# Layer 0's experts: biases on ScalarE, one product on VectorE, the clamps on GpSimd, and one norm for two

## The chip, the cores and the metric

The kernel runs on one core of one Trainium2 chip. A core has a matrix engine (TensorE, "PE" in the profile, with its weight loads shown apart as "PEld"), VectorE ("DVE"), ScalarE ("ACT"), GpSimd ("POOL") and SyncE ("SP", which here only issues DMAs). The engines run their own instruction streams in order and meet at semaphores. The metric is the device time of one execution in microseconds (us). The kernel before took 299.5 us, the median of three runs (298.97 to 300.48).

## The reference

A two-layer Perceiver over 256 latent rows (8 batches of 32 rows, 128 wide) and a context of 8 x 512 rows. All data are float32. Each block adds to `x`:

```
x = x + xattn0(norm(x), ctx)            # cross attention, 16 heads of 8
x = x + attn0(norm(x))                  # differential self attention
x = x + ffn0(norm(x))                   # 8 experts, top 2, plus a shared expert
x = x + xattn1(ctx, norm(x), mask)      # 16 heads of 64; norms its latents once more
x = x + attn1(norm(x))                  # linear attention
x = x + ffn1(norm(x))                   # 8 experts, hidden 512
```

The two places that the change touches:

```
# ffn0, for each of 9 experts (8 routed, 1 shared)
h = (x @ w1.T + b1) * (x @ w3.T + b3)             # 2 * 128 columns, even and odd ones apart
g = minimum(h[..., ::2], 7);  l = clip(h[..., 1::2], -7, 7)
a = g * sigmoid(1.702 * g) * (l + 1);   y = a @ w2.T + b2
# xattn1: the latents are normed by the block around it, and again inside
n = (x - mean(x)) / sqrt(var(x) + 1e-5)
latents = (n - mean(n)) * rsqrt(var(n) + 1e-5) * g_latent + b_latent
```

## The kernel before

The 256 rows are two tiles of 128 (`t` = 0 and 1). The program is cut into named blocks such as `scores0.3.1`, `hid0.0.4` or `lat.1`; the last numbers of an expert's block are the tile and the expert (0 to 8). Each engine has a table (`PE_ORDER`, `ACT_ORDER`, `DVE_ORDER`, `POOL_ORDER`) that gives the order of its blocks, and the kernel emits each engine's instructions in just that order. Nothing is scheduled at run time: an engine whose next block waits for a semaphore stands still, whatever comes behind. `CHAIN` and `FIRST` only assert that an order is legal. Where a block copies a result out of PSUM (`p0T`, `weight`, `prep` and so on), it stands in the table of ACT or of DVE, and so the tables also share the copies out between the two.

TensorE's results go through a ring of seven PSUM banks (`bank(key)`). TensorE waits until the bank's last user has been copied out (`wait_bank_free`), and the reader waits until it is filled (`wait_filled`). SP issues all loads in one fixed order; the last are the 16 loads of layer 1's expert weights into four slots (`wraw`), each slot reloaded when TensorE has transposed it.

The two tiles are staggered. Tile 0 goes through attention 0, self attention (`dproj`, `dval`, `dscore`, `dsoft`, `dprob`, `daT`, `dpv`, `doT`, `dout`), its experts (`hid0`, `act0`, `y0`) and the latents (`ln.3`, `ln.4`, `lat`), while TensorE fills the gaps with attention 0 of tile 1 and with transposes of weights (`weight.*`). Then comes attention 1 (`lat1`, `scores1`, `p1T`, `av1`), with the experts of tile 1 between its pieces, then the linear block and layer 1's experts.

One expert `hid0.t.i` goes through these steps before the change:

- PE: four products into one PSUM bank, columns 0 to 255 for `w1` and 256 to 511 for `w3` (even and odd rows apart).
- ACT (L808): adds the bias to the `w1` half, two instructions of 128x128, into `hid`; then releases `h_act`.
- DVE (L1207, L1209): `(h3 + b3) * h1` for the even and the odd columns, straight from PSUM into `tmp`; then (L1211) the minimum with 7 for the even columns, which releases `g_ready`.
- POOL (L641): clamps the odd columns, which releases `l_ready`.
- ACT (`act0`, L816): the tanh of the even columns, once `g_ready` is there.
- DVE (`act0`, L1217, L1223): `(l + 1) * g`, and, once the tanh is there, `(tanh + 1)` times that.
- PE: `y0`, and then DVE (`y0`, L1196) adds it to `x`, weighted by the gate.

`hid` and `tmp` have two buffers, used by experts in turn. The latents: `ln.3` (DVE: statistics, L877, L880, L882; POOL: the power -1/2, L552), `ln.4` (DVE writes the normed rows, L885, and takes their statistics; POOL: a power again), `lat` (DVE: L885, L1230, L1231). On PE, `lat` transposes the result.

Of the kernel before, what the change touches and what calls it, by code (L numbers as in the profile page):

```python
# [47 lines left out]
prep.5.0 scores0.2.0 scores0.2.1 scores0.2.2 scores0.2.3 scores0.3.0 scores0.3.1 scores0.3.2 scores0.3.3 prep.5.1
weight.w11T.1 weight.w11T.2 p0T.2.0 p0T.2.1 av0.1.2 av0.1.3 p0T.2.2 weight.w2T.2 prep.5.2 p0T.2.3 prep.6.0
weight.w11T.3 weight.w13T.8 av0.2.0 av0.2.1 av0.2.2 av0.2.3 weight.w11T.4 p0T.3.0 p0T.3.1 weight.w11T.5 p0T.3.2  # L50
prep.6.1 prep.6.2 p0T.3.3 prep.7.0 scores0.4.0 scores0.4.1 scores0.4.2 scores0.4.3 scores0.5.0 scores0.5.1
scores0.5.2 scores0.5.3 av0.3.0 sums0.0 weight.w11T.6 p0T.4.0 p0T.4.1 av0.3.1 av0.3.2 spread0.0 av0.3.3
weight.w11T.7 weight.w12T.0 prep.7.1 weight.woT.0 out0.0 p0T.4.2 p0T.4.3 weight.w12T.1 prep.7.2 av0.4.0 av0.4.1
xT.1.0 scores0.6.0 scores0.6.1 scores0.6.2 scores0.6.3 dproj.0 dval.0 weight.w12T.2 dscore.0 lam_rows p0T.5.0
p0T.5.1 p0T.5.2 p0T.5.3 p0T.6.0 p0T.6.1 av0.4.2 av0.4.3 av0.5.0 av0.5.1 scores0.7.0 scores0.7.1 scores0.7.2
scores0.7.3 daT.0 p0T.6.2 av0.5.2 dpv.0 av0.5.3 av0.6.0 av0.6.1 av0.6.2 xnT.0 p0T.6.3 p0T.7.0 weight.w12T.3 p0T.7.1
p0T.7.2 doT.0 weight.w12T.4 weight.g.0 dout.0 av0.6.3 sums0.1 av0.7.0 av0.7.1 p0T.7.3 xT.2.0 gate0.0 hid0.0.0
hid0.0.1 weight.w12T.5 hid0.0.2 spread0.1 av0.7.2 av0.7.3 xnT.1 hid0.0.3 weight.w12T.6 cwT0.0 hid0.0.4 out0.1
hid0.0.5 y0.0.0 hid0.0.6 y0.0.1 hid0.0.7 xT.1.1 y0.0.2 y0.0.3 hid0.0.8 y0.0.4 dproj.1 y0.0.5 y0.0.6 y0.0.7 dval.1
y0.0.8 dscore.1 lat.0 weight.w12T.7 q1.0.0 q1.0.1 qk.0.0 qk.0.1 qk.0.2 qk.0.3 lat1.0 scores1.0.0 scores1.0.1  # L60
scores1.0.2 scores1.0.3 lat1.1 scores1.1.0 scores1.1.1 scores1.1.2 daT.1 xnT.2 xnT.3 scores1.1.3 p1T.0.0 p1T.0.1
p1T.0.2 p1T.0.3 p1T.0.4 dpv.1 lat1.2 av1.0.0 scores1.2.0 av1.0.1 p1T.1.0 p1T.1.1 scores1.2.1 av1.0.2 scores1.2.2
av1.0.3 scores1.2.3 doT.1 p1T.1.2 p1T.1.3 lat1.3 p1T.1.4 av1.0.4 dout.1 scores1.3.0 av1.1.0 scores1.3.1 xnT.4
scores1.3.2 xT.2.1 scores1.3.3 hid0.1.0 hid0.1.1 gate0.1 p1T.2.0 av1.1.1 hid0.1.2 av1.1.2 p1T.2.1 cwT0.1 hid0.1.3
hid0.1.4 av1.1.3 p1T.2.2 y0.1.0 av1.1.4 hid0.1.5 y0.1.1 p1T.2.3 hid0.1.6 hid0.1.7 p1T.2.4 y0.1.2 y0.1.3 av1.2.0
hid0.1.8 p1T.3.0 av1.2.1 y0.1.4 y0.1.5 p1T.3.1 av1.2.2 p1T.3.2 av1.2.3 p1T.3.3 y0.1.6 y0.1.7 av1.2.4 p1T.3.4 y0.1.8
av1.3.0 av1.3.1 av1.3.2 av1.3.3 av1.3.4 lat.1 xnT.5 q1.1.0 q1.1.1 qk.1.0 qk.1.1 qk.1.2 qk.1.3 oT1.0.0 oT1.0.1 lat1.4
# [15 lines left out]
scores0.3.2 scores0.3.3 p0T.2.0 p0T.2.1 p0T.2.2 weight.w13T.8 weight.w11T.3 weight.w11T.4 p0T.3.1 weight.w11T.5
p0T.3.3 prep.7.0 scores0.4.0 scores0.4.1 scores0.4.2 scores0.4.3 scores0.5.0 scores0.5.1 scores0.5.2 sums0.0
weight.w11T.6 scores0.5.3 weight.w11T.7 prep.7.1 weight.w12T.0 p0T.4.3 xT.1.0 weight.w12T.1 scores0.6.0 scores0.6.1
scores0.6.2 dproj.0 scores0.6.3 p0T.5.1 p0T.5.0 dsoft.0.0 dsoft.0.1 p0T.6.0 p0T.5.3 p0T.5.2 daT.0 scores0.7.0
scores0.7.1 dpv.0 scores0.7.2 scores0.7.3 xnT.0 p0T.6.3 p0T.7.0 weight.w12T.3 p0T.7.1 doT.0 xT.2.0 gate0.0 hid0.0.0
sums0.1 hid0.0.1 act0.0.0 weight.w12T.5 hid0.0.2 act0.0.1 xnT.1 hid0.0.3 weight.w12T.6 hid0.0.4 act0.0.2 cwT0.0
hid0.0.5 act0.0.3 hid0.0.6 xT.1.1 act0.0.4 act0.0.5 hid0.0.7 hid0.0.8 act0.0.6 act0.0.7 dproj.1 act0.0.8 lat.0
weight.w12T.7 q1.0.0 q1.0.1 dsoft.1.0 qk.0.0 dsoft.1.1 qk.0.1 qk.0.2 qk.0.3 scores1.0.0 scores1.0.1 scores1.0.2  # L90
scores1.0.3 scores1.1.0 scores1.1.1 daT.1 scores1.1.2 xnT.3 scores1.1.3 p1T.0.0 dpv.1 p1T.0.1 p1T.0.4 scores1.2.0
scores1.2.1 p1T.1.0 p1T.1.1 doT.1 scores1.2.2 p1T.1.3 scores1.2.3 p1T.1.2 yT.0 scores1.3.0 p1T.1.4 xT.2.1 xnT.4
# [1657 lines left out]
```

## Time and profile before

| what | value |
|---|---|
| median of three runs | 299.5 us |
| profiled execution | 297.7 us |
| its span, first to last instruction | 296.0 us |
| mean granted TensorE clock | 0.983 of full speed |
| busy: PE, DVE, ACT, POOL | 269.1, 208.0, 141.9, 97.4 us |
| instructions in the span | 5954 |

The page gives, for each engine, the time in which it was busy in the span; the rest it waited. PE is the busiest with 91% of the span, so the time to look for is the 27 us in which PE is idle, and the stretches in which its clock is at the lower of two levels. The idle time of another engine costs nothing unless PE waits behind it.

### The profile page before, as it was taken

The numbers are of one execution on the slowest core, as the hardware profiler recorded it, in microseconds if no ns is written. First come the engines' busy times: TensorE is split into PE (matmuls) and PEld (weight loads), VectorE is DVE, ScalarE is ACT, GpSimd is POOL, SyncE is SP. The second block draws the span as 40 slices with busy tenths as digits, with TensorE's granted clock in tenths as the row PEclk, the third lists the DMA queues.
The fourth block names the chain that finished last, engine by engine and source line by source line (L and its number), as shares of the span: only waits on it lengthen the run. The fifth ranks groups of instructions, "written<-read, shape, count | busy, mean of one in ns | idle before, by whom it ended". The sixth has DMA issues, their size and how long they took to land.

```text
span 296.0 us, 5954 instructions
## 1 busy us (share of the span) xinstructions
PE 269.1 (91%) x2067; PEld 198.1 (67%) x2067; DVE 208.0 (70%) x617; ACT 141.9 (48%) x370; POOL 97.4 (33%) x164
## 2 busy tenths in 40 slices
...
GB/s 182 352 281 101 328 151 72 109 36 103 19 24 2 39 0 2 1 0 2 0 2 0 2 2 0 0 2 1 2 0 0 1 2 0 2 0 3 9 0 11
DMA packets 15092, 13.65 MB, mean 46 GB/s; under 512 B 1910, under 2 KB 12632, under 8 KB 14936
## 3 DMA queue, kind: packets, MB, share of 16 engines
...
q10 hardware_dynamic: 22, 0.00, 0.0%
...
## 4 chain that ended last, share of the span: by engine, by line
PE 59%; DVE 16%; SPq 9%; issue 6%; ACT 5%; DMA 2%; POOL 2%; DVEq 0%; ACTq 0%; POOLq 0%
PE banks L1293 47%; PE banks L1298 12%; SPq L467 9%; ACT big L730 3%; DMA wkv<-in_L_xattn_Wkv 2%; DVE x_sb L1196 2%; DVE tmp L1207 1%; DVE tmp L1217 1%; POOL big L631 1%; DVE xln L885 1%; POOL rstd L552 1%; DVE nmax L998 1%; DVE kblk L1058 1%; ACT k0T L666 1%; DVE tmp L1211 1%
## 5 line engine op out<-in xcount | busy, mean ns | idle before, releaser
L1298 PE MATMUL banks<-ident,big 128*128 128x128 f32 (+1 forms) x288 | 39.9, 276 | 0.9 <-DVE sc L1123 0.6
L1298 PEld LDWEIGHTS banks<-ident,big 128*128 128x128 f32 (+1 forms) x288 | 32.2, 137 | 11.9 <-issue 9.9
L631 POOL TENSOR_SCALAR big<-big,rinv 128x544 f32<-128x544 f32 x32 | 22.6, 727 | 49.0 <-DVE rinv L993 49.0
L730 ACT ACTIVATE big<-big,nmax 128x544 f32<-128x544 f32 x32 | 23.8, 746 | 30.3 <-DVE nmax L1017 30.2
L552 POOL TENSOR_TENSOR rstd<-rstd,minus_half 128x1 f32<-128x1 f32 (+2 forms) x21 | 15.5, 738 | 64.9 <-DVE rstd L882 62.2
L666 ACT ACTIVATE pT<-banks 128x512 f32<-128x512 f32 (+2 forms) x48 | 26.5, 578 | 19.1 <-PE banks L1298 17.6
L1293 PE MATMUL banks<-pT,ctx_sb 128*128 128x512 f32 x64 | 31.4, 597 | 0.3 <-DVE v L1047 0.3
L1017 DVE CUSTOM_DVE_ANT_0 big<-banks,negmask,nlat 128x512 f32<-128x512 f32 x32 | 23.5, 747 | 7.3 <-PE banks L1293 6.7
L730 ACT ACTIVATE big<-banks,nmax 128x512 f32<-128x512 f32 x32 | 21.7, 689 | 6.3 <-DVE nmax L998 6.3
L872 DVE COPY pT<-banks 128x512 f32<-128x512 f32 (+1 forms) x26 | 17.5, 684 | 8.2 <-PE banks L1298 7.7
L998 DVE TENSOR_REDUCE nmax<-banks 128x1 f32<-128x512 f32 x32 | 20.0, 680 | 1.8 <-PE banks L1293 1.8
L1293 PEld LDWEIGHTS banks<-xT,w13T 128*128 128x128 f32 x144 | 17.5, 192 | 2.6 <-issue 1.1
L1293 PE MATMUL banks<-xT,w13T 128*128 128x128 f32 x144 | 19.0, 278 | 0.0
L845 ACT ACTIVATE hid<-banks,cols 128x128 f32<-128x128 f32 x44 | 12.5, 368 | 11.6 <-PE banks L1293 11.6
L1293 PE MATMUL banks<-w12T,hid 128*128 128x128 f32 x128 | 16.9, 277 | 0.7 <-ACT cwT L666 0.4
L1293 PE MATMUL banks<-k0T,qblk 32*128 32x512 f32 x64 | 14.7, 629 | 2.5 <-ACT big L730 1.6
L1293 PE MATMUL banks<-xT,w11T 128*128 128x128 f32 x128 | 16.9, 279 | 0.0
L1293 PEld LDWEIGHTS banks<-w12T,hid 128*128 128x128 f32 x128 | 15.4, 192 | 1.9 <-issue 0.8
L1293 PEld LDWEIGHTS banks<-pT,ctx_sb 128*128 128x128 f32 x64 | 11.0, 191 | 8.4 <-issue 8.1
L1293 PEld LDWEIGHTS banks<-xT,w11T 128*128 128x128 f32 x128 | 15.3, 192 | 1.1 <-issue 0.9
L641 POOL TENSOR_SCALAR tmp<-tmp 128x128 f32<-128x128 f32 x18 | 6.1, 337 | 30.2 <-DVE tmp L1209 30.0
L1293 PE MATMUL banks<-ctxT,k0T 128*128 128x512 f32 x32 | 15.7, 598 | 0.0
...
## 6 DMA issues: line engine op xcount, KB each, us to landing
...
```

The lines of the kernel that those rows point to most:

```text
L467: sp.dma_start(dst, src).then_inc(loaded, 16)
L552: return nc.gpsimd.tensor_tensor(dst, src, minus_half[:, 0:src.shape[1]], ALU.pow)
L631: nc.gpsimd.tensor_scalar(t, t, rinv[:, k:k + 1], 1.0, ALU.mult, ALU.mult).then_inc(p_ready, 1)
L641: nc.gpsimd.tensor_scalar(tmp[:, k % 2, 1, :], tmp[:, k % 2, 1, :], 7.0, -7.0, ALU.min, ALU.max).then_inc(l_ready, 1)
L666: copied(nc.scalar.activation(dst, src, ACT.Copy), key)
L730: return nc.scalar.activation(dst, src, ACT.Exp, bias=nmax[:, k:k + 1], scale=scale, accum_out=rsum[:, k:k + 1])
L845: ins = nc.scalar.activation(hid[:, e % 2, k, :], bank(key)[:, P * k:P * k + P], ACT.Relu, bias=cols[:, 22 + KH * e + k:23 + KH * e + k])
L872: copied(nc.vector.tensor_copy(dst, src), key)
L998: nc.vector.tensor_reduce(nmax[:, k:k + 1], bank(("scores0", b, g)), AX, ALU.max, negate=True).then_inc(s_max, 1)
L1017: copied(nc.vector.tensor_tensor_reduce(out=big[:, (b % 2) * G + g, 0:S], in0=bank(key), in1=negmask[:, b, :], scale=-1.0, scalar=nlat[:, ...
L1293: return nc.tensor.matmul(dst, lhsT, rhs, start=start, stop=stop, tile_position=at)
L1298: return nc.tensor.transpose(dst, src, ident[0:k, 0:k])
```

## The change

For each of the 18 expert passes (9 experts, 2 tiles):

- ACT now adds both biases: four instructions of 128x128 instead of two, `h1 + b1` into `hid` and `h3 + b3` into `tmp`. They free the PSUM bank. From the third expert on, ACT first waits until DVE has multiplied (`g_ready`) and finished (`a_ready`) the expert two before, since `tmp` is now written by ACT.
- DVE does one product of 128x256, both operands in SBUF, in the place of two from PSUM and the minimum.
- POOL does both clamps, two instructions of 128x128, after DVE's product.
- The tanh on ACT and both steps of `act0` on DVE now wait for POOL (`l_ready`).

`ln.4` is gone: since the variance of the normed rows is v / (v + eps), both norms together are `(x - mean) / sqrt(v * (1 + eps) + eps^2)`, and `ln.3` computes that with other constants in the same instruction. `lat` then reads `x` itself.

All four order tables are new, from the first line to the last, and with them the share of the copies out between ACT and DVE.

```
@@ ACT @@
-                h1 = bank(("hid0", t, i))[:, 0:2 * P].rearrange("p (r t) -> p r t", r=2)
+                    act.wait_ge(g_ready, k - 2)
+                    act.wait_ge(a_ready, k - 2)
+                h = bank(key).rearrange("p (w r t) -> p w r t", w=2, r=2)
                 for r in range(2):
-                    ins = nc.scalar.activation(hid[:, k % 2, r, :], h1[:, r, :], ACT.Identity, bias=bcol[:, r, e:e + 1])
-                ins.then_inc(h_act, 1)
+                    nc.scalar.activation(hid[:, k % 2, r, :], h[:, 0, r, :], ACT.Identity, bias=bcol[:, r, e:e + 1])
+                for r in range(2):
+                    ins = nc.scalar.activation(tmp[:, k % 2, r, :], h[:, 1, r, :], ACT.Identity, bias=bcol[:, r, NE0 + e:NE0 + e + 1])
+                copied(ins, key)
             def act0(t, i):
-                act.wait_ge(g_ready, k)
+                act.wait_ge(l_ready, k)
@@ DVE @@
-                step(nc.vector.scalar_tensor_tensor(tmp[:, k % 2, 0, :], h3[:, 0, :], ..., hid[:, k % 2, 0, :], ALU.add, ALU.mult))
-                copied(nc.vector.scalar_tensor_tensor(tmp[:, k % 2, 1, :], h3[:, 1, :], ..., hid[:, k % 2, 1, :], ALU.add, ALU.mult), ("hid0", t, i))
-                nc.vector.tensor_scalar(tmp[:, k % 2, 0, :], tmp[:, k % 2, 0, :], 7.0, None, ALU.min).then_inc(g_ready, 1)
+                wait_copied(dve, ("hid0", t, i))
+                nc.vector.tensor_tensor(tmp[:, k % 2, 0:2, :], tmp[:, k % 2, 0:2, :], hid[:, k % 2, 0:2, :], ALU.mult).then_inc(g_ready, 1)
@@ POOL @@
-                wait_copied(pool, ("hid0", t, i))
+                pool.wait_ge(g_ready, k)
+                nc.gpsimd.tensor_scalar(tmp[:, k % 2, 0, :], tmp[:, k % 2, 0, :], 7.0, 1.0, ALU.min, ALU.mult)
                 nc.gpsimd.tensor_scalar(tmp[:, k % 2, 1, :], tmp[:, k % 2, 1, :], 7.0, -7.0, ALU.min, ALU.max).then_inc(l_ready, 1)
@@ DVE, the norms @@
+                if twice:
+                    return nc.vector.tensor_scalar(dst, var, 1.0 + LN_EPS, LN_EPS * LN_EPS, ALU.mult, ALU.add)
-                step(normalised(lat[:, t, :], xln[:, t, :], 34 + t))
+                step(normalised(lat[:, t, :], x_sb[:, t, :], 34 + t))
@@ the order tables, two lines of DVE's @@
-...
-act0.0.1 hid0.0.3 out0.1 ln.1.1 act0.0.2 hid0.0.4 xT.1.1 act0.0.3 hid0.0.5 y0.0.0 y0.0.1 act0.0.4 y0.0.2 hid0.0.6
+xT.2.0 gate0.0 best0.0 hid0.0.0 act0.0.0 hid0.0.1 spread0.1 act0.0.1 hid0.0.2 heads0.1 hid0.0.3 act0.0.2 y0.0.0
+...
```

Three places in the orders. The first is DVE among the experts of tile 0, before the change: blocks `hid0.0.2` (`tmp<-banks,bcol,hid` and the minimum), `act0.0.1`, `hid0.0.3`.

```order
L1207 SCALAR_TENSOR_TENSOR tmp<-banks,bcol,hid 128x128
L1209 SCALAR_TENSOR_TENSOR tmp<-banks,bcol,hid 128x128
L1211 TENSOR_SCALAR tmp<-tmp 128x128
L1217 SCALAR_TENSOR_TENSOR tmp<-tmp 128x128
L1223 SCALAR_TENSOR_TENSOR hid<-hid,tmp 128x128
L1207 SCALAR_TENSOR_TENSOR tmp<-banks,bcol,hid 128x128
L1209 SCALAR_TENSOR_TENSOR tmp<-banks,bcol,hid 128x128
L1211 TENSOR_SCALAR tmp<-tmp 128x128
```

And DVE now, in the same stretch (line numbers are those of the changed kernel): `hid0.0.3` is the product `tmp<-tmp,hid`, then come `act0.0.2`, `y0.0.0`, `y0.0.1`, `hid0.0.4`, `act0.0.3`.

```order
L1205 TENSOR_TENSOR tmp<-tmp,hid 128x256
L1210 SCALAR_TENSOR_TENSOR tmp<-tmp 128x128
L1216 SCALAR_TENSOR_TENSOR hid<-hid,tmp 128x128
L1197 TENSOR_TENSOR x_sb<-banks,x_sb 128x128
L1199 SCALAR_TENSOR_TENSOR x_sb<-banks,cw,x_sb 128x128
L1205 TENSOR_TENSOR tmp<-tmp,hid 128x256
L1210 SCALAR_TENSOR_TENSOR tmp<-tmp 128x128
L1216 SCALAR_TENSOR_TENSOR hid<-hid,tmp 128x128
```

Three instructions of an expert have become one, and an expert's own `act0` now often stands close behind its product.

The second is POOL where tile 0's experts end, before: the last clamps, the two powers of `ln.3.0` and `ln.4.0`, then `norm1.0` and `norm1.1` (`big<-big,rinv`), and only then a context product (`ctx_sb<-ctx_sb,bcast`).

```order
L641 TENSOR_SCALAR tmp<-tmp 128x128 x5
L552 TENSOR_TENSOR rstd<-rstd,minus_half 128x1 x2
L631 TENSOR_SCALAR big<-big,rinv 128x544 x8
L614 TENSOR_TENSOR ctx_sb<-ctx_sb,bcast 128x512
L552 TENSOR_TENSOR small<-small,minus_half 128x16
```

POOL now, from the last clamps of tile 0:

```order
L641 TENSOR_SCALAR tmp<-tmp 128x128
L642 TENSOR_SCALAR tmp<-tmp 128x128
L552 TENSOR_TENSOR rstd<-rstd,minus_half 128x1
L614 TENSOR_TENSOR ctx_sb<-ctx_sb,bcast 128x512
L631 TENSOR_SCALAR big<-big,rinv 128x544 x4
L616 TENSOR_TENSOR ctx_sb<-ctx_sb,bcast 128x512
```

One power is left, and the context product `cnorm.7.1` (L614) has moved to just behind it.

The third is PE around the first transpose that needs the `wkv` load, before:

```order
L1293 MATMUL banks<-lowr,w12T 128x64 x2
L1298 MATMUL banks<-ident,w11T 128x128 x4
L1298 MATMUL banks<-ident,big 128x128 x4
L1298 MATMUL banks<-ident,w11T 128x128 x4
L1298 MATMUL banks<-ident,big 128x128 x4
L1293 MATMUL banks<-ctxT,w0T 128x512
L1298 MATMUL banks<-ident,big 128x128 x4
L1293 MATMUL banks<-pT,v 32x128 x12
L1298 MATMUL banks<-ident,wkv 128x128 x4
```

And now:

```order
L1291 MATMUL banks<-ident,wraw 128x128 x4
L1286 MATMUL banks<-k0T,qblk 128x512 x8
L1286 MATMUL banks<-pT,v 32x128 x12
L1286 MATMUL banks<-ctxT,w0T 128x512
L1286 MATMUL banks<-w0T,ctxT 128x128 x4
L1291 MATMUL banks<-ident,big 128x128 x4
L1291 MATMUL banks<-ident,wkv 128x128 x4
```

The `wkv` transposes have moved behind the first `wraw` transposes (`weight.w11T.0`) and the eight score products of batches 2 and 3.

## Rows read from the trace of the kernel before

**Rows 1.** Windows: us, busy PE, PEld, DVE, ACT, POOL (instructions), clock, DMA
```profile
0.00:103.50 103.50, 89.47 (x841) 65.28 (x841) 79.80 (x214) 57.02 (x134) 56.93 (x99) 0.98 0.41 129
...
103.50:126.81 23.31, 19.15 (x182) 16.95 (x181) 21.41 (x76) 10.89 (x37) 3.64 (x10) 1.00 0.00 1
126.81:131.02 4.21, 0.70 (x33) 0.47 (x33) 2.60 (x12) 0.00 (x0) 1.10 (x2) 0.82 0.00 0
139.99:296.00 156.01, 151.96 (x961) 108.04 (x961) 95.96 (x301) 68.79 (x189) 35.70 (x53) 1.00 0.01 2
```

**Rows 2.** Waits of PE: engine, tile, line waited for: us in total, times, longest
```profile
PE banks L1298 <- DVE lat L1231: 3.3, 1, 3.3
PE banks L1293 <- DVE tmp L1209: 3.2, 5, 0.9
...
PE banks L1298 <- DVE xln L885: 1.6, 2, 1.1
PE banks L1298 <- DMA wkv<-in_L_xattn_Wkv: 1.6, 1, 1.6
...
PE banks L1298 <- DVE kblk L1145: 1.5, 1, 1.5
```

**Rows 3.** Windows again: the expert stages of tile 0 and of tile 1
```profile
106.41:126.81 20.40, 16.24 (x157) 14.04 (x155) 19.29 (x64) 9.14 (x30) 3.64 (x10) 1.00 0.00 1
170.79:195.44 24.65, 23.76 (x154) 17.87 (x153) 19.87 (x72) 15.18 (x47) 7.21 (x14) 1.00 0.00 1
```

**Rows 4.** DVE's groups by shape: count, busy us, mean ns, idle before
```profile
L1209 DVE SCALAR_TENSOR_TENSOR tmp<-banks,bcol,hid 128x128 f32<-128x128 f32 x18 | 6.3, 351 | 0.6
...
L1207 DVE SCALAR_TENSOR_TENSOR tmp<-banks,bcol,hid 128x128 f32<-128x128 f32 x18 | 6.2, 347 | 0.9 <-ACT hid L808 0.8
...
L1211 DVE TENSOR_SCALAR tmp<-tmp 128x128 f32<-128x128 f32 x18 | 4.0, 222 | 0.0
...
L1145 DVE TENSOR_TENSOR kblk<-sc 128x256 f32<-128x256 f32 x4 | 1.7, 424 | 0.1
```

**Rows 5.** Two lines by themselves: ns min/median/max, first and last start in us
```profile
L641 POOL TENSOR_SCALAR tmp<-tmp x18: 294/294/404, 107.2 to 191.9; 128x128 f32<-128x128 f32 x18
...
L1223 DVE SCALAR_TENSOR_TENSOR hid<-hid,tmp x18: 291/292/1328, 109.1 to 193.2; 128x128 f32<-128x128 f32 x18
```

**Rows 6.** Timeline (start us, length us): ACT's pair of biases; DVE, tile 0's latents
```profile
113.61 0.63 ACT L808 ACTIVATE hid<-banks,bcol 128x128 f32<-128x128 f32 x2 [0.47 <-PE banks L1293]
...
128.22 0.35 DVE L885 TENSOR_SCALAR xln<-x_sb,mv,rstd 128x128 f32<-128x128 f32 x1 [0.67 <-POOL rstd L552]
...
129.96 0.35 DVE L885 TENSOR_SCALAR lat<-xln,mv,rstd 128x128 f32<-128x128 f32 x1 [0.66 <-POOL rstd L552]
...
130.88 1.28 DVE L1111 TENSOR_TENSOR vblk<-banks,maskv 128x512 f32<-128x512 f32 x2
```

**Rows 7.** Timeline of DVE and POOL at 73.5 us
```profile
73.54 1.27 DVE L885 TENSOR_SCALAR xln<-x_sb,mv,rstd 128x128 f32<-128x128 f32 x1 [0.73 <-POOL rstd L552]
...
73.46 1.26 POOL L616 TENSOR_TENSOR ctx_sb<-ctx_sb,bcast 128x512 f32<-128x512 f32 x1
```

**Rows 8.** Timeline of PE, the 16 products of `q1` in tile 0 and in tile 1
```profile
132.14 3.62 PE L1293 MATMUL banks<-latT,wq 128*128 128x128 f32 x16
...
200.79 2.05 PE L1293 MATMUL banks<-latT,wq 128*128 128x128 f32 x16
```

**Rows 9.** Timeline of DVE: copies out ahead of `ln.1.0` and of `dout.0`
```profile
71.51 0.69 DVE L872 COPY pT<-banks 128x512 f32<-128x512 f32 x1 [0.17 <-PE banks L1298]
...
99.77 0.69 DVE L872 COPY w12T<-banks 128x512 f32<-128x512 f32 x1
```

**Rows 10.** The `wraw` loads: issue on SP; first transpose (in us); times to landing
```profile
29.86 18.91 SPq L467 DMA_DIRECT2D wraw<-in_L_ffn_w  x7
...
L1298 PE MATMUL banks<-ident,wraw x24: 272/273/327, 41.5 to 56.2; 128*128 128x128 f32 x24
...
DMA to landing us min/median/max: 2.3/2.8/8.9
```

More of the change, by code:

```diff
@@ L48 @@
[L48 to L67, printed above, removed]
@@ new lines @@
+prep.6.0 p0T.2.3 p0T.3.0 weight.w11T.3 av0.2.1 av0.2.2 av0.2.3 av0.3.0 prep.6.1 weight.w11T.4 weight.w11T.5 p0T.3.1
+prep.6.2 p0T.3.2 p0T.3.3 prep.7.0 scores0.4.0 scores0.4.1 scores0.4.2 scores0.4.3 scores0.5.0 scores0.5.1
+scores0.5.2 scores0.5.3 spread0.0 weight.woT.0 p0T.4.0 av0.3.1 av0.3.2 av0.3.3 prep.7.1 prep.7.2 weight.w11T.6
+weight.w11T.7 weight.w2T.2 av0.4.0 p0T.4.1 out0.0 weight.w12T.0 p0T.4.2 weight.w12T.1 p0T.4.3 weight.w12T.2 xT.1.0
+scores0.6.0 scores0.6.1 scores0.6.2 scores0.6.3 lam_rows av0.4.1 dproj.0 dval.0 dscore.0 p0T.5.0 p0T.5.1 p0T.5.2
@@ new lines @@
+p0T.5.3 av0.4.2 av0.4.3 av0.5.0 av0.5.1 p0T.6.0 p0T.6.1 scores0.7.0 scores0.7.1 scores0.7.2 scores0.7.3 daT.0
+p0T.6.2 av0.5.2 dpv.0 av0.5.3 av0.6.0 av0.6.1 weight.g.0 p0T.6.3 av0.6.2 p0T.7.0 p0T.7.1 weight.w12T.3 p0T.7.2 doT.0
+p0T.7.3 dout.0 sums0.1 av0.6.3 xnT.0 weight.w12T.4 av0.7.0 av0.7.1 xT.2.0 gate0.0 hid0.0.0 hid0.0.1 hid0.0.2
+spread0.1 hid0.0.3 weight.w12T.5 cwT0.0 av0.7.2 av0.7.3 hid0.0.4 y0.0.0 hid0.0.5 y0.0.1 hid0.0.6 hid0.0.7 out0.1
+y0.0.2 y0.0.3 weight.w12T.6 hid0.0.8 xT.1.1 xnT.1 y0.0.4 y0.0.5 dproj.1 y0.0.6 y0.0.7 dval.1 y0.0.8 dscore.1 lat.0
@@ L83 @@
[L83 to L92, printed above, removed]
```

167 lines of the change are left out of this document (86 added, 81 removed).

## The prediction

> **What bounds the kernel now.** I read the table of windows first. PE is busy for 152.0 of the 156.0 us after 140 us, so there only PE's own work counts, about the same before and after. Before that it is not: PE idles 14.0 us up to 103.5, 4.2 us in tile 0's expert stage, and 3.5 of 4.2 us while the latents are normed [rows 1]. The list of PE's waits says on what: on the latents (3.3 us, once), on a DVE instruction of the experts (3.2 us in five waits), on the normed rows of `xT` (1.6), on the `wkv` load (1.6), on the softmax of self attention (`kblk`, 1.5) [rows 2]. Then the windows of the expert stages. In tile 0 DVE is busy for 19.3 of 20.4 us and ACT for 9.1: DVE sets the pace, 2.27 us an expert. In tile 1 PE is busy for 23.8 of 24.7 us: attention 1 fills the gaps, and the experts' pace is hidden [rows 3]. So the change can act at three places: the waits before 103.5 us, which only the new orders touch; tile 0's experts; and the latents behind them.
>
> **Tile 0's experts: the product and the clamps.** DVE loses 0.347 + 0.351 + 0.222 us and gains one product of 128x256, for which the nearest row, a 128x256 product from SBUF, has 0.424 [rows 4]: 0.50 us less, 4.5 us over nine experts. If DVE's load were all, the stage would shrink by that. But the path of one expert grows. Four biases on ACT are two pairs of 0.63 us [rows 6], 1.25; the product 0.42; two clamps on POOL of 0.29, 0.59; `l + 1` on DVE 0.29, with the tanh on ACT beside it; the last product 0.29 [rows 4, 5]. With some 0.06 us for each of five handoffs (an estimate: the 1.74 us between the two norms in rows 6 hold five instructions and such gaps) that is 3.15 us (2.84 and 0.30), and only then may ACT begin the expert two further on, since it now writes `tmp`. Two buffers allow one expert per 1.6 us at best, less than 2.27; but the engines run in order, and now each stands in its own queue waiting for POOL. Behind DVE's `act0` stand the next product, `spread0.1`, `heads0.1`, `dproj.1` and the `y0` sums; behind ACT's tanh stand the next biases, for which PE's banks wait.
>
> I walked the new orders by hand with these durations, from the first product at 106.4. The last step of `act0` ends at 108.4, 110.3, 113.8, 116.1, 117.0, 120.4, 123.2, 124.9 and 127.2 for the nine experts. The large steps are where DVE does `heads0.1` (three instructions) between two products, and where ACT has its tanh ahead of the next biases. The last `y0` sum ends at 129.2, against 126.8 before. Of these 2.4 us, 1.28 are not lost: `dval.1` (`vblk`, two copies) has moved from behind the latents [rows 6] to ahead of the last sums. An expert then takes 2.4 us in place of 2.27: DVE is relieved, and the stage is no shorter. I take +2.4; the bounds are -2.7 (DVE's load alone, -4.0 for what is not overlapped already, +1.28) and +6 (2.8 us an expert).
>
> **The latents.** Without `ln.4` the stretch from the first normed write to the second falls away, 1.74 us [rows 6], on a path on which PE waits. But in POOL's new order the context product `cnorm.7.1` stands right behind the one power that is left. The trace has that neighbourhood: at 73.46 us POOL begins such a product, and the DVE instruction of the same form as the one that norms the latents, 0.08 us later, takes 1.27 us in place of 0.35 [rows 6, 7]; one of the steps of `act0` took 1.33 in place of 0.29 [rows 5]. So 0.92 us come back; the bounds are 0 (POOL starts late enough) and 1.4. The Trainium skill (GPSIMD Engine Reference, Key points) says that GpSimd shares its SBUF interfaces with VectorE and contends with instructions in a 2-port mode or with two SBUF inputs. The trace agrees with the 1.27 us. The rule speaks against the new product too: the old ones took one operand from PSUM, the new one takes both from SBUF, and POOL's clamps double beside it; held for both clamps it would cost 9 x 0.59 = 5.3 us in the stage, as much as rival 2. By the row a clamp grows from 0.294 to 0.404 at most [rows 5], some 0.1 us an expert, which I leave inside the bounds of the stage.
>
> **The clock.** Behind the wait for the latents PE ran at the lower of its levels: the 16 products of `q1` took 3.62 us in tile 0 and 2.05 in tile 1 [rows 8], and the window of the wait has a mean granted clock of 0.82 [rows 1]. By the walk PE idles 2 to 3 us there again, so I take no gain; the bounds are 0 and -1.6. `xnT.2` now stands in the gap behind `qk.0.3`, where PE waits for copies: -0.5, bounds -0.5 and 0.
>
> **The orders before 103.5 us.** The same blocks stand between the same milestones of PE, so what changes is the waits. `wkv` moves behind the first `wraw` transposes and the eight score products, so its 1.6 us go [rows 2]. What is late next is `wraw`, issued at 29.9 and landed at the latest 8.9 us later, at 38.8 [rows 10]; its first transpose came at 41.5 [rows 10] and, with some 2 us less of work and waits ahead of it, moves to about 39. Ahead of `ln.1.0` and ahead of `dout.0`'s addition DVE made a copy of 0.69 us on the very path that PE waits for [rows 9]; both have moved to elsewhere: -0.7 (PE's longest wait on `xln` is 1.1 [rows 2]) and -0.4. The copy of `w12T.2` ahead of the softmax is now ACT's, and that of `lam_rows` comes earlier: -0.3 of the 1.5 us on `kblk`. That is -3.0. Waits that the new order makes itself can't be seen in this trace: the bounds are -5 (a third of the 14 us) and +1.
>
> **The rest.** Tile 1's stage has 0.9 us of idle PE [rows 3], of which I take 0.4 as gained: an expert may take 2.7 us there before PE notices. The second norm of tile 1 lies under PE's attention. Bounds -0.9 and +1.5. The tail after layer 1's experts is as it was.
>
> **The sum.** -3.0 + 2.4 - 1.74 + 0.92 - 0.5 - 0.4 = -2.3 us on the profiled execution's 297.7 (span 296.0). The median of the runs is 1.8 us above the profiled one; on it, 299.5 - 2.3 = 297.2 us.
>
> **The rivals.**
>
> 1. DVE's load decides and the path of one expert overlaps. For it: DVE is busy for 95% of that stage, and 1.6 us an expert are possible. Against: the waits for POOL stand in line in DVE and ACT. Then the experts give -2.7 and not +2.4, tile 1 the whole 0.9, and PE's wait is so short that the clock stays up (-1.6): -3.0 - 2.7 - 1.74 + 0.92 - 0.5 - 0.9 - 1.6 = -9.5, 290.0 us.
> 2. The slower side: the serial path through POOL sets the pace, with little overlap. The place is ACT, which holds the next biases behind a tanh that waits for POOL. At 2.8 us an expert tile 0 costs +6.0 in place of +2.4 and tile 1 +0.5 in place of -0.4, since its 24.7 us no longer hide nine experts: +2.2, 301.7 us. It decides from about 2.65 us an expert, where the sum is zero; without any overlap, 3.15 us an expert, it is about 308.
> 3. The waits before 103.5 us only move to the next load or copy. For it: DVE is busy there for 79.8 of 103.5 us [rows 1]. Then the first term is 0, and the time 300.2 us.
>
> **How the numbers follow.** My forecast has 0.45, rival 1 0.25, rival 2 0.20, rival 3 0.10. About 0.5% (1.5 us) is what a measurement of this kernel can tell from no change. The forecast's own range is 294.5 to 299; three parts in ten of it lie within 0.5% of 299.5, and nearly all the rest below, so faster has 0.45 x 0.65 + 0.25 = 0.54. Slower takes most of rival 2 and some of rival 3: 0.23; no change the other 0.23. For eight times in ten the range runs from 290.5, close to rival 1, to 302.5, just past rival 2.
>
> **What would show it.** The experts: from the first 128x256 product to the last `y0` sum of tile 0 near 22.8 us, with DVE busy for clearly less than before and its idle time ended by POOL or by ACT's tanh; near 17.7 us speaks for rival 1, over 25 for rival 2. The latents: one power between `y0` and `lat`, and the norm of `lat` at about 1.3 us beside L614; 0.35 would refute it. No wait for `wkv`, and PE at the first expert's products near 100.5 where it was at 103.5 [rows 1]; if it is there no earlier, rival 3. The products of `q1` in tile 0 near 3.6 us; near 2.1 the clock stayed up. What would make it wrong: a new wait of over 2 us before 100 us, or a pace in tile 1 that PE sees.

## The result and the profile after

The changed kernel takes 303.2 us (median of 4 runs, 300.97 to 304.13), the kernel before 299.2 in runs beside them: a ratio of 1.0128, with a 95% interval from 1.0076 to 1.0180. It is slower, where the forecast was 297.2 us. The profiled execution has a span of 302.1 us (296.0 before) and a mean granted clock of 0.960 (0.983 before).

I cut both spans at the same four events: PE's first product of tile 0's experts, the end of the last `y0` sum of tile 0, PE's transpose of `lat`, the end (before: 103.55, 126.81, 131.02 and 296.0 us). The windows after (span, busy PE, PEld, DVE, ACT, POOL, clock, DMA share, GB/s), for [rows 1]; the third line begins at DVE's first 128x256 product, for [rows 3]:

```profile
0.00:105.93 105.93, 92.97 (x841) 67.77 (x842) 78.93 (x210) 60.28 (x139) 56.06 (x99) 0.95 0.41 126
105.93:134.21 28.28, 22.79 (x214) 19.60 (x213) 19.33 (x59) 15.79 (x55) 9.26 (x19) 0.88 0.00 1
108.78:134.21 25.43, 19.94 (x189) 16.87 (x188) 17.40 (x48) 13.76 (x48) 9.26 (x19) 0.87 0.00 1
134.21:137.61 3.40, 0.08 (x7) 0.00 (x0) 2.55 (x8) 0.00 (x0) 1.79 (x2) 0.71 0.00 0
137.61:302.10 164.49, 159.47 (x1014) 115.12 (x1014) 94.27 (x285) 81.19 (x225) 40.18 (x60) 0.99 0.01 2
```

| stretch | before, us | after, us | difference | forecast |
|---|---|---|---|---|
| to the first expert product | 103.55 | 105.93 | +2.4 | -3.0 |
| experts of tile 0, to the last sum | 23.26 | 28.28 | +5.0 | +2.4 |
| to the transpose of `lat` | 4.21 | 3.40 | -0.8 | -0.8 |
| the rest | 164.98 | 164.49 | -0.5 | -0.9 |

Two stretches carry all of the loss. PE is idle for 26.8 us of the span, as before; it is busy 6.2 us longer with the same instructions, because more of them ran at the lower clock level. Up to the first expert product it is idle for 13.0 us in place of 14.0, and busy for 93.0 in place of 89.5.

**The experts.** POOL's groups (count, busy us, mean ns, idle before) and DVE's and ACT's waits for it, for [rows 4, 5]:

```profile
L641 POOL TENSOR_SCALAR tmp<-tmp 128x128 f32<-128x128 f32 x18 | 12.0, 666 | 29.0 <-DVE tmp L1205 28.6
L642 POOL TENSOR_SCALAR tmp<-tmp 128x128 f32<-128x128 f32 x18 | 5.7, 317 | 1.1
...
L1205 DVE TENSOR_TENSOR tmp<-tmp,hid 128x256 f32<-128x256 f32 x18 | 7.5, 422 | 5.1 <-ACT tmp L813 4.9
L1210 DVE SCALAR_TENSOR_TENSOR tmp<-tmp 128x128 f32<-128x128 f32 x18 | 5.4, 301 | 6.0 <-POOL tmp L642 5.9
L819 ACT ACTIVATE hid<-tmp 128x128 f32<-128x128 f32 x18 | 5.6, 314 | 8.5 <-POOL tmp L642 8.5
```

The clamp that was there before (a minimum, then a maximum; now L642) still has a mean of 0.32 us. The new one (L641: a minimum with 7, then a multiplication by 1) has the same shape and a mean of 0.67, with a median of 0.64 us. DVE, busy for 19.3 of 20.4 us before, is now busy for 17.4 of 25.4, and what it waits for is POOL (L1210) and ACT's biases (L1205), while ACT's tanh waits 8.5 us for POOL.

**Ahead of the experts.** PE's waits, for [rows 2]:

```profile
PE banks L1291 <- DVE lat L1224: 3.3, 1, 3.3
...
PE banks L1286 <- ACT w12T L667: 1.5, 1, 1.5
...
PE banks L1291 <- DVE kblk L1148: 1.3, 1, 1.3
...
PE banks L1291 <- DMA wraw<-in_L_ffn_w: 0.4, 1, 0.4
```

The `wkv` wait is gone and `wraw` costs 0.4, as forecast. But there is a wait of 1.5 us for a copy of `w12T` on ACT. PE's timeline shows where (start, length, and in brackets the wait), first after and then before, where the same product waited 0.47 us for another copy; ACT's timeline after shows what held the copy:

```profile
76.01 0.43 PE L1286 MATMUL banks<-pT,v 128*32 128x128 f32 x8
77.97 2.05 PE L1286 MATMUL banks<-xT,ws 128*128 128x128 f32 x8 [1.53 <-ACT w12T L667]
79.81 2.52 PE L1286 MATMUL banks<-ws,sc 128*128 128x256 f32 x8
```

```profile
76.77 1.13 PE L1293 MATMUL banks<-xT,ws 128*128 128x128 f32 x8 [0.47 <-ACT w12T L666]
77.73 1.89 PE L1293 MATMUL banks<-ws,sc 128*128 128x256 f32 x8
```

```profile
76.56 0.69 ACT L731 ACTIVATE big<-banks,nmax 128x512 f32<-128x512 f32 x1 [0.93 <-DVE nmax L1005]
77.14 0.19 ACT L731 ACTIVATION_READ_ACCUMULATOR big<-banks,nmax 128x1 f32 x1
77.23 0.59 ACT L667 ACTIVATE w12T<-banks 128x512 f32<-128x512 f32 x1
```

`dproj.0` wants the bank in which `weight.w12T.2` lies. ACT's new order copies that block behind `scores0.6.0`, which waits for DVE's row maximum. So PE stands still, and the products behind the wait (L1286, `xT,ws` and `ws,sc`) take 2.05 and 2.52 us, where the same ones took 1.13 and 1.89 before. Four windows show the clock (0.53 is nearly all of the stretch at the lower level); the second and third lie around this wait, the last in the experts' stage:

```profile
64.00:68.00 4.00, 4.00 (x33) 2.49 (x33) 3.55 (x6) 2.64 (x8) 0.00 (x0) 0.57 0.02 4
74.40:77.80 3.40, 2.04 (x19) 1.11 (x19) 2.49 (x6) 2.12 (x6) 3.22 (x6) 0.98 0.34 104
77.80:81.30 3.50, 3.33 (x13) 3.08 (x14) 1.89 (x3) 2.30 (x8) 0.88 (x3) 0.53 0.00 0
125.60:132.50 6.90, 6.32 (x23) 5.61 (x22) 4.59 (x12) 2.19 (x8) 1.45 (x4) 0.52 0.00 0
```

The first of them lies ahead of the wait: PE is at the lower level from 64 to 68 us too, where the kernel before has 1.00. No experiment below is aimed at that stretch.

**The latents.** The norm of `lat` beside the context product, and `q1`, for [rows 6 to 8]:

```profile
135.64 1.27 DVE L892 TENSOR_SCALAR lat<-x_sb,mv,rstd 128x128 f32<-128x128 f32 x1 [0.68 <-POOL rstd L552]
```

```profile
135.57 1.26 POOL L614 TENSOR_TENSOR ctx_sb<-ctx_sb,bcast 128x512 f32<-128x512 f32 x1
```

```profile
138.74 3.62 PE L1286 MATMUL banks<-latT,wq 128*128 128x128 f32 x16
```

### The profile page after: what moved, and what is told of

Read it like the earlier page. It is cut to its first block, busy times and chain, and to the rows that moved or that the text cites. A ratio compares the mean times of both kernels' runs of the same rounds, so it can differ in the third digit from the quotient of the medians.

```text
span 302.1 us, 5915 instructions
## 1 busy us (share of the span) xinstructions
PE 275.3 (91%) x2067; PEld 202.5 (67%) x2067; DVE 195.1 (65%) x560; ACT 157.3 (52%) x419; POOL 107.3 (36%) x180
## 4 chain that ended last, share of the span: by engine, by line
PE 60%; DVE 15%; SPq 9%; issue 4%; ACT 4%; POOL 4%; DMA 3%; DVEq 0%; ACTq 0%; POOLq 0%
PE banks L1286 48%; PE banks L1291 12%; SPq L467 9%; DMA wraw<-in_L_ffn_w 3%; DVE nmax L1005 3%; POOL tmp L641 2%; POOL big L631 1%; DVE tmp L1205 1%; ACT big L731 1%; POOL tmp L642 1%; ACT k0T L667 1%; DVE kblk L1065 1%; ACT hid L811 1%; DVE x_sb L1199 1%; DVE hid L1216 1%
## 5 line engine op out<-in xcount | busy, mean ns | idle before, releaser
L631 POOL TENSOR_SCALAR big<-big,rinv 128x544 f32<-128x544 f32 x32 | 22.8, 731 | 52.4 <-DVE rinv L1000 52.3
L667 ACT ACTIVATE pT<-banks 128x512 f32<-128x512 f32 (+2 forms) x49 | 27.5, 580 | 20.9 <-PE banks L1291 18.8
L552 POOL TENSOR_TENSOR rstd<-rstd,minus_half 128x1 f32<-128x1 f32 (+2 forms) x19 | 14.4, 759 | 63.7 <-DVE rstd L889 55.4
L1286 PE MATMUL banks<-pT,ctx_sb 128*128 128x512 f32 x64 | 31.5, 594 | 0.8 <-DVE v L1054 0.8
L848 ACT ACTIVATE hid<-banks,cols 128x128 f32<-128x128 f32 x52 | 14.7, 370 | 14.6 <-PE banks L1286 14.6
L641 POOL TENSOR_SCALAR tmp<-tmp 128x128 f32<-128x128 f32 x18 | 12.0, 666 | 29.0 <-DVE tmp L1205 28.6
L875 DVE COPY pT<-banks 128x512 f32<-128x512 f32 (+1 forms) x25 | 16.7, 682 | 4.5 <-PE banks L1291 4.2
L1286 PEld LDWEIGHTS banks<-xT,w13T 128*128 128x128 f32 x144 | 17.6, 192 | 2.9 <-issue 2.3
L1286 PE MATMUL banks<-xT,w13T 128*128 128x128 f32 x144 | 18.7, 278 | 0.0
L1286 PE MATMUL banks<-w12T,hid 128*128 128x128 f32 x128 | 17.1, 278 | 0.5 <-DVE hid L1258 0.3
L1286 PEld LDWEIGHTS banks<-w12T,hid 128*128 128x128 f32 x128 | 15.6, 192 | 2.3 <-issue 1.3
L1286 PE MATMUL banks<-xT,w11T 128*128 128x128 f32 x128 | 16.6, 276 | 0.0
L1286 PEld LDWEIGHTS banks<-xT,w11T 128*128 128x128 f32 x128 | 15.4, 192 | 1.2 <-issue 1.2
L1199 DVE SCALAR_TENSOR_TENSOR x_sb<-banks,cw,x_sb 128x128 f32<-128x128 f32 x32 | 11.1, 348 | 7.8 <-PE banks L1286 7.4
L1286 PE MATMUL banks<-k0T,qblk 32*128 32x512 f32 x64 | 13.8, 634 | 2.5 <-ACT big L731 1.1
L1286 PEld LDWEIGHTS banks<-pT,ctx_sb 128*128 128x128 f32 x64 | 10.8, 191 | 7.6 <-issue 7.4
```

The lines of the kernel that those rows point to most:

```text
L552: return nc.gpsimd.tensor_tensor(dst, src, minus_half[:, 0:src.shape[1]], ALU.pow)
L631: nc.gpsimd.tensor_scalar(t, t, rinv[:, k:k + 1], 1.0, ALU.mult, ALU.mult).then_inc(p_ready, 1)
L641: nc.gpsimd.tensor_scalar(tmp[:, k % 2, 0, :], tmp[:, k % 2, 0, :], 7.0, 1.0, ALU.min, ALU.mult)
L667: copied(nc.scalar.activation(dst, src, ACT.Copy), key)
L848: ins = nc.scalar.activation(hid[:, e % 2, k, :], bank(key)[:, P * k:P * k + P], ACT.Relu, bias=cols[:, 22 + KH * e + k:23 + KH * e + k])
L875: copied(nc.vector.tensor_copy(dst, src), key)
```

## The experiments

Each ratio is to the kernel before, in runs on the same chip, with its 95% interval. The changed kernel has 1.0128. Where an edit exchanges whole tables or functions, its fence names them in short. Theory A, at the start: the path through POOL, made longer by the slow clamp, is the loss. Theory B: the new orders are the loss.

**The clamp alone.**

```
-nc.gpsimd.tensor_scalar(tmp[:, k % 2, 0, :], tmp[:, k % 2, 0, :], 7.0, 1.0, ALU.min, ALU.mult)
+nc.gpsimd.tensor_scalar(tmp[:, k % 2, 0, :], tmp[:, k % 2, 0, :], 7.0, NEG, ALU.min, ALU.max)
```

> The changed kernel with one thing altered: the clamp of the even columns on POOL is a minimum with 7 and a maximum with -2^127 (which changes nothing) in place of a minimum and a multiplication by 1. Theory A (the path through POOL paces tile 0's experts, and the multiplying clamp at 0.64 us in place of 0.29 made it longer): L641 falls to 0.29 us, tile 0's expert stage from 28.3 us to about 25 (9 x 0.35 = 3.1 us), the time to 298.5 to 300.5 us. Theory B (the new orders cost the time, whatever the clamp takes): L641 falls, the stage stays over 27 us and the time over 302.

Measured: 1.0039 [1.0004, 1.0073], 299.97 us. L641 by itself (ns min/median/max), and the stage:

```profile
L641 POOL TENSOR_SCALAR tmp<-tmp x18: 292/293/402, 111.5 to 197.2; 128x128 f32<-128x128 f32 x18
```

```profile
108.16:132.58 24.42, 20.18 (x214) 17.21 (x213) 18.87 (x59) 15.39 (x55) 5.82 (x19) 1.00 0.00 1
```

The stage is 3.9 us shorter: about 9 x 0.35 = 3.1 us if every clamp lay on its path; and PE no longer drops to the lower clock in it (1.00, where it was 0.88), to which I put the rest. A was right on the clamp, but 0.4% stays.

**The norm alone, and the two crossings of code and orders.** The first is the kernel before with `ln.3`, `lat` and the constants of the change; the second the changed functions in the old tables; the third the old `hid0` and `act0` in the new tables.

```
-y0.0.8 ln.3.0 ln.4.0 lat.0
+y0.0.8 ln.3.0 lat.0
```

> The kernel before with the merged norm alone, in its own orders without ln.4. Theory A: the 1.74 us between the two norms go from PE's wait for lat, and nothing else changes: 297.0 to 298.0 us (ratio to before 0.993 to 0.996). Theory B says the same. A rival: PE's shorter wait keeps the clock up, q1 takes 2.1 us in place of 3.6, and it is 295.5 to 296.5.

```
-PE_ORDER, ACT_ORDER, DVE_ORDER, POOL_ORDER = new
+PE_ORDER, ACT_ORDER, DVE_ORDER, POOL_ORDER = old, without ln.4
-hid0.0.4 act0.0.2 cwT0.0 hid0.0.5 act0.0.3 hid0.0.6 xT.1.1 act0.0.4 act0.0.5 hid0.0.7 hid0.0.8 act0.0.6
+act0.0.2 cwT0.0 hid0.0.4 act0.0.3 hid0.0.5 act0.0.4 hid0.0.6 xT.1.1 act0.0.5 hid0.0.7 act0.0.6 hid0.0.8
```

> The changed kernel's experts and merged norm in the orders of the kernel before (without ln.4; in ACT's order of tile 0 act0.0.2, act0.0.3, act0.0.4 and act0.0.6 and cwT0.0 stand ahead of the biases that wait for them, as the new waits demand). Theory A: the stage of tile 0 is as long as in the changed kernel, over 26 us, and the time 301 to 306. Theory B: with the old orders the time is at or under that of the kernel before, 296 to 299.

```
-h_act, hid0, act0 = new
+h_act, hid0, act0 = old
-best0.1 scores1.3.3 xnT.4 hid0.1.2 hid0.1.3
+best0.1 hid0.1.2 scores1.3.3 xnT.4 hid0.1.3
```

> The experts as they were before (bias and product in one on DVE, minimum on DVE, one clamp on POOL) with the merged norm, in the new orders (hid0.1.2 two blocks earlier in DVE's order, as the old way of freeing the bank demands). Theory A: the stage of tile 0 is again near 20 to 22 us, latents and the rest as in the changed kernel, the time 295 to 298. Theory B: over 301.

Measured: the norm alone 0.9908 [0.9874, 0.9941], 295.35 us, the best so far and 2.7 us under the kernel before, where both theories had 1.74. In its profile the stretch to the transpose of `lat` takes 2.46 us in place of 4.21, as expected, and `q1` still 3.60, against the rival; 1.0 us more is gained behind it, which nobody expected. New code (with the slow clamp) in old orders 1.0412 [1.0369, 1.0455], 311.14 us; old code in new orders 1.0253 [1.0201, 1.0305], 305.41 us. A's times are too low in both (301 to 306 and 295 to 298); B is right on the second (over 301) and wrong on the first (296 to 299). Both crossings are worse than the changed kernel, so neither theory can be read from them, and I take it that an order belongs to its code. With the old code in the new orders PE waits for DVE to free the experts' banks, which ACT frees earlier in the new code:

```profile
PE banks L1299 <- DVE tmp L1210: 5.1, 4, 1.9
```

So I cut the tables across instead, at tile 0's first gate, up to which PE has done the same blocks in both (`xnT.0` and `sums0.1`, which ACT's two tables have on different sides of it, follow).

**New orders ahead of the experts only, and old ones ahead only.**

```
-order[e] = old[e]
+order[e] = new[e][:gate0_0] + old[e][gate0_0:]
```

> The kernel of e2_norm_only (old experts, merged norm) with the new orders up to the first gate of tile 0 (gate0.0 on PE and ACT, best0.0 on DVE, the first expert on POOL) and the old ones from there on. Theory C (the forecast's step: the new orders save waits ahead of the experts): PE's idle time ahead of the first expert falls by about 3 us and the time to 292 to 293.5 us. Theory D (they save 1 us of idle time or less, and bring one or two more stretches at the lower clock): 295 to 298 us, with the first expert's products on PE at 104 us or later.

```
-order[e] = new[e]
+order[e] = old[e][:gate0_0] + new[e][gate0_0:]
```

> The kernel of e1_min_max (new experts with the clamp by minimum and maximum, merged norm) with the old orders up to the same point and the new ones from there on. Theory D: one to three us faster than e1_min_max's 300.0: 297 to 299, with the expert stage again near 24.4 us. Theory C: one to three us slower, 301 to 303.

Measured: 1.0064 [1.0036, 1.0092], 300.16 us, and 0.9972 [0.9945, 0.9999], 297.24 us. With the two kernels above this is a square:

| | old experts, old orders | new experts (quick clamp), new orders |
|---|---|---|
| old orders ahead | 0.9908 | 0.9972 |
| new orders ahead | 1.0064 | 1.0039 |

The new orders ahead cost 1.6% in one column and 0.7% in the other. C falls: what I had counted as a gain of 3.0 us is a loss, by the ratios some 4.7 and 2.0 us. D has the direction in both, but the first loss is larger than it said (300.16, for 295 to 298). The windows up to the first expert product, of the norm alone, of new orders ahead and of old orders ahead:

```profile
0.00:103.34 103.34, 91.07 (x842) 66.72 (x842) 80.21 (x214) 56.86 (x134) 56.72 (x99) 0.97 0.43 129
```

```profile
0.00:106.81 106.81, 93.04 (x841) 67.89 (x842) 77.96 (x210) 60.24 (x139) 56.03 (x99) 0.95 0.40 125
```

```profile
0.00:103.71 103.71, 89.69 (x841) 65.58 (x842) 78.30 (x214) 56.92 (x134) 56.84 (x99) 0.98 0.43 128
```

With the new orders ahead PE is busy 2.0 and 3.4 us longer than in the two others, with the same instructions, that is at a lower clock; it is idle 1.5 us longer than in the first and 0.3 shorter than in the other (12.3, 13.8 and 14.0 us). One profile alone would not show it: the new code in old orders, which has the old orders ahead too, reached its first expert product only at 107.26 us, with 93.85 us busy at a clock of 0.94. The many runs decide, by their times and by their clocks: the median of the mean granted clock is 0.983 and 0.981 in the two kernels with the old orders ahead, and 0.960 and 0.964 in the two with the new ones.

**Keeping PE's clock up by dummy work.**

```
+for _ in range({("xT", 1, 0): 5, ("daT", 0): 8, ("xT", 2, 0): 5, ("lat", 0): 10}.get(key, 0)):
+    tr(bank(key)[:, 0:P], ident[:])
```

> The kernel of e2_norm_only with transposes of the identity on PE, into the bank that is to be filled next, ahead of four waits of tile 0 (5 ahead of xT.1.0, 8 ahead of daT.0, 5 ahead of xT.2.0, 10 ahead of lat.0); they compute nothing that is used. Theory E (after its waits PE runs at the lower clock, and that is what these waits cost most): the stretches at 0.5 behind the waits go, q1 takes 2.1 us in place of 3.6, and the time falls by 2 to 4 us, to 291.5 to 293.5. Rival: the dummy work stands in the way of the real one and the clock falls all the same: 295 to 297.

Measured: 0.9979 [0.9949, 1.0009], 297.08 us, against 0.9908 without. Theory E falls as a way to gain; the time is just past the rival's 297. PE's timeline behind the latents, with the dummy transposes and (second fence) without:

```profile
127.37 1.31 PE L1299 MATMUL banks<-ident 128*128 128x128 f32 x10
129.00 0.33 PE L1299 MATMUL banks<-ident,lat 128*128 128x128 f32 x1 [0.32 <-DVE lat L1232]
...
129.69 2.05 PE L1294 MATMUL banks<-latT,wq 128*128 128x128 f32 x16
131.68 3.41 PE L1294 MATMUL banks<-oT,wkT 64*128 64x128 f32 x32
136.93 1.05 PE L1294 MATMUL banks<-latT,k0T 128*128 128x32 f32 x8 [1.84 <-ACT k0T L667]
137.81 4.52 PE L1294 MATMUL banks<-ctxT,k0T 128*128 128x512 f32 x6
```

```profile
129.93 3.60 PE L1294 MATMUL banks<-latT,wq 128*128 128x128 f32 x16
133.46 2.86 PE L1294 MATMUL banks<-oT,wkT 64*128 64x128 f32 x32
137.52 1.05 PE L1294 MATMUL banks<-latT,k0T 128*128 128x32 f32 x8 [1.20 <-ACT k0T L667]
138.40 3.68 PE L1294 MATMUL banks<-ctxT,k0T 128*128 128x512 f32 x8
```

The clock stayed up through `q1`: 2.05 us in place of 3.60. PE then came early to the next copy and waited 1.84 us in place of 1.20, and the lower clock followed on the wide products: six took 4.52 us, where eight took 3.68. The clock as a whole did not fall, against the rival (a mean granted clock of 0.988 in the median of the runs, 0.983 without); the low stretch came at another place.

**The context product later; the copy of `w12T.2` earlier.**

```
-ln.3.0 cnorm.7.1 norm1.0 cnorm.7.2
+ln.3.0 norm1.0 cnorm.7.1 cnorm.7.2
```

> The kernel of e1_min_max with cnorm.7.1 on POOL behind norm1.0 in place of directly behind the power of ln.3.0. The forecast's term: the norm of lat takes 0.35 us in place of 1.28, the stretch from the last sum to lat's transpose 2.5 us in place of 3.4, the time 0.9 us less than e1_min_max (300.0): about 299.1. Rival: the 0.9 us are lost again, since PE behind lat waits for something else: 300.0.

> The kernel of e6_old_orders_ahead (old orders ahead, new experts with the clamp by minimum and maximum) with cnorm.7.1 behind norm1.0. The two gains add up: 0.9 us less than e6_old_orders_ahead's ratio of 0.997, so 0.994, near e2_norm_only's 0.991 and not under it, since the expert stage is 1 us longer. Rival: without the longer path the new experts are the better ones: under 0.989.

```
-weight.w12T.1 xT.1.0 scores0.6.0 weight.w12T.2 scores0.6.1
+weight.w12T.1 weight.w12T.2 xT.1.0 scores0.6.0 scores0.6.1
```

> The changed kernel with one block moved: ACT's copy weight.w12T.2 ahead of xT.1.0 and scores0.6.0 in place of behind scores0.6.0. Theory D (the new orders ahead cost time because this copy holds the bank that PE wants for dproj.0: PE waits 1.53 us at 76.4, and the products behind it run at the lower clock): that wait goes, the products of dproj.0 and dval.0 take 3.0 us in place of 4.3, and the time falls by 1.5 to 3 us, a ratio to before of 1.003 to 1.008 where the changed kernel has 1.013. Rival: PE only waits at the softmax of self attention instead (kblk, 1.3 us now): ratio 1.011 to 1.015.

> The kernel of e5_new_orders_ahead (new orders ahead, old experts, merged norm) with weight.w12T.2 on ACT ahead of xT.1.0. Theory D: most of the 1.6% that the new orders ahead cost goes: ratio 0.993 to 1.000 in place of 1.006. Rival: the low clock ahead comes from elsewhere in the new orders: ratio 1.003 to 1.007.

The second and the fourth of these stand on the kernels with old and with new orders ahead. Measured: the product later 1.0014 [0.9982, 1.0045] against 1.0039, and 0.9930 [0.9904, 0.9956] against 0.9972. Each pair of intervals overlaps, but both moved the same way, by 0.25% and 0.4%, and the rows are plain:

```profile
131.75 0.34 DVE L890 TENSOR_SCALAR lat<-x_sb,mv,rstd 128x128 f32<-128x128 f32 x1 [0.66 <-POOL rstd L550]
```

The copy earlier: 1.0035 [1.0004, 1.0066] against 1.0128, and with the old experts 0.9914 [0.9883, 0.9945] against 1.0064. One word moved in one table is worth 0.9% and 1.5%. PE's timeline of the first:

```profile
75.99 0.42 PE L1284 MATMUL banks<-pT,v 128*32 128x128 f32 x8
76.35 1.16 PE L1284 MATMUL banks<-xT,ws 128*128 128x128 f32 x8
77.37 1.99 PE L1284 MATMUL banks<-ws,sc 128*128 128x256 f32 x8
...
81.39 1.97 PE L1289 MATMUL banks<-ident,big 128*128 128x128 f32 x16
```

The wait is gone, the products take 1.16 and 1.99 us, and what came at 83.86 comes at 81.39. The rival, that PE would wait at the softmax instead, falls: `kblk` stays at 1.3 us. The granted clock, in the median of the runs, goes from 0.960 to 0.971, and with the old experts from 0.960 to 0.974: up, but not to the 0.98 of the old orders ahead. The low stretch from 64 to 68 us is still there (0.57 in the profile of the first).

**All three.** The clamp, the context product and the copy, as above, in the changed kernel.

> The changed kernel with three things altered: the clamp by minimum and maximum, cnorm.7.1 behind norm1.0, weight.w12T.2 on ACT ahead of xT.1.0. Theory: what each was worth adds up (0.009, 0.0025 and 0.005 to 0.01): ratio to before 0.991 to 0.997 where the changed kernel has 1.013. Rival: the waits only move, 0.999 to 1.004.

Measured: 0.9904 [0.9872, 0.9936], 295.76 us. The three singles (0.9, 0.25 and 0.9%) give 2.1% together, the kernel with all of them 2.2%. It beats both kernels, and stands level with the norm alone (0.9908). So with these three mended the new experts and the new orders bring nothing beside the merged norm that these runs can tell (each interval is 0.3% either way).

**What makes a clamp slow.** The nine experts of a tile each with another pair for the even columns, in one profiled execution:

```
+if i == 0: nc.gpsimd.tensor_scalar(gt, gt, 7.0, NEG, ALU.min, ALU.max)
+if i == 1: nc.gpsimd.tensor_scalar(gt, gt, 7.0, 1.0, ALU.min, ALU.mult)
...
+if i == 4: nc.gpsimd.tensor_scalar(gt, gt, 7.0, 7.0, ALU.min, ALU.min)
...
+if i == 7: nc.gpsimd.tensor_scalar(gt, gt, NEG, 7.0, ALU.max, ALU.min)
+if i == 8: nc.gpsimd.tensor_scalar(gt, gt, 7.0, None, ALU.min)
```

> The changed kernel in which each of the nine experts clamps its even columns with another pair of operations on POOL, all of the same result: min and max; min and times 1; times 1 and min; min and plus 0; min and min; plus 0 and min; min and minus 0; max and min; min alone. Theory F (a multiplication is what is slow): 0.64 us for the two pairs with a multiplication, 0.29 for all others. Theory G (two operations of different kinds are slow, comparison and arithmetic): 0.64 us for the five pairs with an addition, a subtraction or a multiplication, 0.29 for the rest. Theory H (only min and max in this order is quick): 0.29 us for the first alone.

POOL's groups (L643 is the first line above, L645 the second, L651 min and min, L657 max and min, L659 min alone):

```profile
L657 POOL TENSOR_SCALAR tmp<-tmp 128x128 f32<-128x128 f32 x2 | 1.4, 700 | 2.6 <-DVE tmp L1223 2.5
...
L645 POOL TENSOR_SCALAR tmp<-tmp 128x128 f32<-128x128 f32 x2 | 1.3, 648 | 1.5 <-DVE tmp L1223 1.5
L651 POOL TENSOR_SCALAR tmp<-tmp 128x128 f32<-128x128 f32 x2 | 1.3, 646 | 1.4 <-DVE tmp L1223 1.3
L659 POOL TENSOR_SCALAR tmp<-tmp 128x128 f32<-128x128 f32 x2 | 1.1, 540 | 2.0 <-DVE tmp L1223 1.9
L643 POOL TENSOR_SCALAR tmp<-tmp 128x128 f32<-128x128 f32 x2 | 0.6, 294 | 7.8 <-DVE tmp L1223 7.8
```

Theories F and G fall, H holds: of these nine only minimum and then maximum is quick. The four that aren't shown (an addition, a subtraction, the multiplication first) had means of 649 to 707 ns (two of each). The means near 700 hold one clamp of 0.65 us and one of about 0.76; what made those longer is not followed up here. It isn't the expert's place: by minimum and maximum all 18 clamps of the kernel above had a median of 293 ns, and by minimum and multiplication all 18 of the changed kernel 640.

## Why the prediction was wrong

- **"The orders before 103.5 us", -3.0: the step that failed.** It stood at +2.4 us in the profile, outside its bounds (-5 and +1), and the square above has it at +4.7 and +2.0. The term counted waits alone and put the clock at nothing: PE's idle time fell by about 1 us of the 3.0, and its busy time rose by 3.5, more of it at the lower level. Some of its parts were right: the wait for `wkv` went, `wraw` took 0.4 us, the transpose of `xT.1.0` came at 74.35 in place of 74.86. But it said that the copy of `w12T.2` "is now ACT's" and took a gain for DVE, without asking who waits for that bank: PE does, for 1.53 us, under the 2 us that the prediction named as a sign of being wrong, and with the lower clock behind that it came out 2.5 us late (83.86 in place of 81.39). Moving the copy gave back 0.9%, some 2.8 us. PE's first expert product came no earlier, as rival 3 had it, but later. The order of ACT and the ring of seven banks would have shown it: `lam_rows`, now ahead of `dproj.0`, makes `w12T.2` the seventh job before it. Even then no gain of 3 us was there: with the copy moved and the old experts the ratio is 0.9914, against 0.9908 with the old orders ahead. Why not stays open; the low stretch at 64 us is one candidate.
- **"Tile 0's experts", +2.4: mechanism right, sizes wrong.** On the cut of the forecast the stage took 25.43 us, not 22.8; the text had put over 25 down to rival 2, and the pace is 2.8 us an expert. The mis-sized term is the second clamp: priced at the 0.29 us of [rows 5], it took 0.64. With the quick clamp PE's stage is 24.42 us, +1.2 on before, of which `dval.1`, moved in front, is 1.28: the walk was 1.2 us too long with the price it used. The row of [rows 5] was a minimum and a maximum; the new clamp had another pair of operations.
- **The contention that the term of the stage kept in its bounds** hardly came, since the two hardly meet: a clamp waits for its own product, and of the 36 clamps of the kernel with the quick clamp four touch another expert's product at all. Where the two overlap by 0.2 us or more, the clamp is longer in every case: with the quick clamp one, of 0.40 us, and in the changed kernel one of L641 (0.75 for 0.64) and three of L642 (0.37, 0.45 and 0.48 for 0.29); the one of L642 in tile 0, on POOL and on DVE:

```profile
124.55 0.45 POOL L642 TENSOR_SCALAR tmp<-tmp 128x128 f32<-128x128 f32 x1
```

```profile
124.42 0.43 DVE L1205 TENSOR_TENSOR tmp<-tmp,hid 128x256 f32<-128x256 f32 x1 [0.66 <-ACT tmp L813]
```

- **The merged norm and `cnorm.7.1`, -1.74 + 0.92 = -0.82:** measured -0.81, and the norm of `lat` 1.27 us beside L614 (1.3 forecast), 0.34 with the product moved. The Trainium skill (GPSIMD Engine Reference, Key points) says that GpSimd's SBUF interfaces are shared with VectorE, with contention for VectorE's instructions in a 2-port mode or with two SBUF inputs; on this step the trace agrees that they contend (1.27 us against 0.34), though no run shows which of the two it is.
- **"The clock", no gain at `q1`:** right, 3.62 us again. What I left out is that it can also cost: I looked for the low clock only behind the latents.
- **The rest, -0.9:** -0.5.
- **The rivals.** The result is rival 2 in its place and nearly at its price (+5.0 where it had 6.0), and at the same time a turn of rival 3 that I had not allowed: the waits ahead did not only move, they cost. By the prediction's own prices each alone lies in the range (301.7 and 300.2 us); together they make 304.7, outside it.
